# Up of the next pair ahead of the down of a pair, and the second set of weight slots filled from the last expert

### What is the reference?

```python
scores = jax.nn.sigmoid(xf @ gate_w.T)
biased = scores + expert_bias
_, sel = jax.lax.top_k(biased, TOP_K)
top_scores = jnp.take_along_axis(scores, sel, axis=-1)

def body(acc, ew):
    e, wu, wd = ew
    w_t = jnp.sum(jnp.where(sel == e, top_scores, 0.0), axis=-1)
    xe = xf * w_t[:, None]
    h = jnp.square(jax.nn.relu(xe @ wu.T))
    return (acc + h @ wd.T, None)
...
x = _layernorm(x + _L0_attn_ref(...), axis=-1)
x = _layernorm(x + _L0_ffn_ref(...), axis=-1)
```

### What was edited?

- Order on TensorE: up(0), up(1), down(0), up(2), down(1) and so on, in place of up(0), down(0), up(1), down(1). VectorE squares pair n before it copies out the results of pair n-1.
- The pairs of experts 0 to 3 are numbered from the front and those of experts 4 to 7 from the back, so that the empty pairs lie between them. The list takes them in turn: 0, 22, 1, 21, ...; even places of the list use set 0, odd places set 1.
- Expert 7 is loaded into set 1 by plain transfers, as expert 0 is into set 0: two quarters are issued ahead of the routing tables, two right after the gathers of the first two pairs. Experts 0 and 7 get at least one pair each.
- In the GpSimd queue the rows of pairs 0 to 3 are gathered ahead of the first indirect weight load. After that each turn issues the up quarters of pair n, the gather of pair n+1 and the down quarters of pair n-1.
- The index table of the rows is made before that of the weights. Each engine's local `wait(...)` is written out as `eng.wait_ge(*at(...))`, the same wait.

The diff, cut to its core:

```diff
-ORDER = [0] + [u for i in range(1, SPLIT) for u in (i, SPLIT + i - 1)]
-NLIST = len(ORDER)
+ORDER = [u for i in range(SPLIT) for u in (i, NPAIR - 1 - i)][:NPAIR]
 assert sorted(ORDER) == list(range(NPAIR))
-FIRST = [2 * _n for _n in range(NLIST + 1)]
-SET = [int(u >= SPLIT) for u in ORDER]
-TURN = [u - SPLIT * int(u >= SPLIT) for u in ORDER]
+FIRST = [2 * _n for _n in range(NPAIR + 1)]
+NLIST = NPAIR
...
-            wait("v_tab", "hot")
+            eng.wait_ge(*at("v_tab", "hot"))
+            eng.wait_ge(*at("v_tab", "tok"))
+            T_.matmul(P[0][:, 64:64 + NBLK], TOK[:, :], ONEHOT[:, :], start=True, stop=True
+                      ).then_inc(*up("p_count", 2))
             T_.matmul(P[6][:, 16:16 + NBLK], c("erow"), ONEHOT[:, :], start=True, stop=True
                       ).then_inc(*up("p_count", 1))
-            wait("v_tab", "tok")
-            T_.matmul(P[0][:, 64:64 + NBLK], TOK[:, :], ONEHOT[:, :], start=True, stop=True
-                      ).then_inc(*up("p_count", 2))
...
             def weights(n, quarter):
-                q = 4 * SET[n] + quarter
-                eng.wait_ge(wsem[q], 64 * (TURN[n] + 1))
+                q = 4 * (n % 2) + quarter
+                eng.wait_ge(wsem[q], 16 + 64 * (n // 2))
                 return SLOT[q]
...
-            def up_group(n):
-
-                wait("a_xt", FIRST[n + 1] - 1)
-                for j in range(HC // 2):
-                    if j % 4 == 0:
-                        w = weights(n, j // 4).rearrange("p (k m) -> p k m", k=KC)
+            def up_half(n, half):
+
+                if half == 0:
+                    eng.wait_ge(*at("a_xt", FIRST[n + 1] - 1))
+                w = weights(n, half).rearrange("p (k m) -> p k m", k=KC)
+                for j in range(4 * half, 4 * half + 4):
                     if j >= 4:
-                        wait("a_relu", n, j - 4)
+                        eng.wait_ge(*at("a_relu", n, j - 4))
                     elif n > 0:
-                        wait("a_relu", n - 1, HC // 2 - 4 + j)
+                        eng.wait_ge(*at("a_relu", n - 1, HC // 2 - 4 + j))
                     for hb in (2 * j, 2 * j + 1):
...
             for blk in range(2):
                 rows_t(blk)
-            for n in range(NLIST):
-                up_group(n)
+
+            for n in range(NLIST + 1):
+                if n < NLIST:
+                    up_half(n, 0)
+                    up_half(n, 1)
                 for half in range(2):
                     if n + 1 < NLIST:
                         rows_t(FIRST[n + 1] + half)
-                    if half == 0:
-                        wait("v_h", n, HC // 2 - 1)
-                    down_half(n, half)
+                    if n > 0:
+                        if half == 0:
+                            eng.wait_ge(*at("v_h", n - 1, HC // 2 - 1))
+                        down_half(n - 1, half)
...
-            V.memset(GROUP[:, 0:1], 2048.0).then_inc(*up("v_set", 2))
-            wait("v_set", 1)
+            V.memset(EX[:, 16:17], float(NPAIR)).then_inc(*up("v_set", 2))
...
-            for n in range(NLIST):
-                squares(n)
+            for n in range(NLIST + 1):
+                if n < NLIST:
+                    squares(n)
                 for half in range(2):
                     for b in range(2):
-                        rows_out(n, half, b)
+                        if n > 0:
+                            rows_out(n - 1, half, b)
...
-            def preload(quarter):
-
-                G.dma_start(SLOT[quarter].rearrange("p (k c) -> p k c", k=4),
-                            wx_d[512 * quarter:512 * quarter + 512, :].rearrange("(k p) c -> p k c", p=128)
-                            ).then_inc(sem["d_pre"], 16)
+            def preload(which, quarter):
+
+                q, row = 4 * which + quarter, 2048 * (7 * which) + 512 * quarter
+                G.dma_start(SLOT[q].rearrange("p (k c) -> p k c", k=4),
+                            wx_d[row:row + 512, :].rearrange("(k p) c -> p k c", p=128)
+                            ).then_inc(wsem[q], 16)
 
             def load(n, quarter):
 
-                q = 4 * SET[n] + quarter
-                if TURN[n] > 0:
-                    m = ORDER.index(ORDER[n] - 1)
-                    wait(*(("p_up", m, 3), ("p_up", m, 7), ("p_dn", m, 1, 0), ("p_dn", m, 1, 1))[quarter])
+                q = 4 * (n % 2) + quarter
+                eng.wait_ge(*at(*(("p_up", n - 2, 3), ("p_up", n - 2, 7), ("p_dn", n - 2, 1, 0),
+                       ("p_dn", n - 2, 1, 1))[quarter]))
...
-            wait("p_r", LAST, KC - 1)
+            eng.wait_ge(*at("p_r", LAST, KC - 1))
             for quarter in range(3):
-                preload(quarter)
-            wait("p_wo", LAST, 3)
-            preload(3)
-            eng.wait_ge(sem["d_pre"], 64)
-            wait("v_tab", "widx")
-            load(0, 0)
-            wait("v_tab", "idx")
+                preload(0, quarter)
+            eng.wait_ge(*at("p_wo", LAST, 3))
+            preload(0, 3)
+            preload(1, 0)
+            eng.wait_ge(*at("p_round", LAST, 7))
+            preload(1, 1)
+            eng.wait_ge(*at("v_tab", "idx"))
             eng.wait_ge(sem["d_x1"], 16 * 16)
-            gather(0)
-            load(0, 1)
-            gather(1)
-            load(0, 2)
-            load(0, 3)
-            for quarter in range(4):
+            for n in range(2):
+                gather(n)
+            eng.wait_ge(*at("p_tok", LAST))
+            preload(1, 2)
+            eng.wait_ge(*at("v_o", LAST, KC - 1))
+            preload(1, 3)
+            for n in range(2, 4):
+                gather(n)
+            eng.wait_ge(*at("v_tab", "widx"))
+            for quarter in range(2):
                 load(2, quarter)
-            gather(2)
-            for quarter in range(4):
-                load(1, quarter)
-            for n in range(3, NLIST):
-                gather(n)
-                for quarter in range(4):
-                    load(n, quarter)
-            wait("p_xt", NBLK - 1)
-            wait("p_up", NLIST - 1, HC // 2 - 1)
+            for n in range(3, NLIST + 1):
+                if n < NLIST:
+                    load(n, 0)
+                    load(n, 1)
+                if n + 1 < NLIST:
+                    gather(n + 1)
+                load(n - 1, 2)
+                load(n - 1, 3)
...
-    put("k256", 256 * np.arange(8)[None, :])
-    put("lt", np.tril(np.ones((NE, NE)), -1).reshape(1, -1))
+    over = np.tile(256 * np.arange(8), (NE, 1))
+    over[[0, NE - 1], 0] = -1
+    put("k256", over.reshape(1, -1))
+    lt = np.zeros((NE, NE + 1))
+    for e in range(NE):
+        if e < NE // 2:
+            lt[e, 0:e] = 1
+        else:
+            lt[e, e:NE] = -1
+            lt[e, NE] = 1
+    put("lt", lt.reshape(1, -1))
```

More of the change, by code:

```diff
@@ L228, in gate_round @@
                 j, half = divmod(m, 2)
-                wait("a_x1", t, j)
+                eng.wait_ge(*at("a_x1", t, j))
                 for i in range(4):
@@ L254, in tokens @@
             def tokens(t):
-                wait("v_hot", t, "s")
+                eng.wait_ge(*at("v_hot", t, "s"))
                 for i in range(8):
@@ L305, in stats @@
             def stats(t):
-                wait("v_o", t, KC - 1)
-                wait("a_osq", t, KC - 1)
+                eng.wait_ge(*at("v_o", t, KC - 1))
+                eng.wait_ge(*at("a_osq", t, KC - 1))
                 if t == 1:
@@ L331, in _ @@
             attention(0)
-            wait("v_acc", "b", KC - 1)
-            wait("v_set", 0)
+            eng.wait_ge(*at("v_acc", "b", KC - 1))
+            eng.wait_ge(*at("v_set", 0))
             for n in range(2):
@@ L338, in _ @@
             ins.then_inc(*up("p_setup"))
-            wait("v_wo", KC - 1)
-            wait("a_cvec")
+            eng.wait_ge(*at("v_wo", KC - 1))
+            eng.wait_ge(*at("a_cvec"))
             for t in range(1, NT):
@@ L379, in rows_t @@
                 if blk >= 1:
-                    wait("a_xt", blk - 1)
+                    eng.wait_ge(*at("a_xt", blk - 1))
                 for k in range(KC):
@@ L512, in norm0 @@
             def norm0(t):
-                wait("p_stat", t)
+                eng.wait_ge(*at("p_stat", t))
                 V.tensor_scalar(MEAN, view(U[0], 0, [2, 4]), 1.0 / C, None, ALU.mult
@@ L657, in add_tokens @@
             def add_tokens(t):
-                wait("p_tok", t)
+                eng.wait_ge(*at("p_tok", t))
                 if t == 1:
@@ L672, in _ @@
                 mixes(0, kc, "kv")
-            wait("a_dec")
+            eng.wait_ge(*at("a_dec"))
             for mc in range(KC):
@@ L717, in _ @@
                             ).then_inc(*up("v_tab", "over"))
-            wait("v_tab", "over")
+            eng.wait_ge(*at("v_tab", "over"))
             V.tensor_reduce(ex(PAIRS), K8, AX.X, ALU.add).then_inc(*up("v_tab", "pairs"))
-            wait("v_tab", "pairs")
-            V.tensor_tensor(K8, view(EX, PAIRS, [0, 8], [1, 8]),
```

(32 more changed lines are left out.)

331 lines of the change are left out of this document (161 added, 170 removed).

### What did one profiled run look like?

How to read it: one execution, slowest core, us unless ns; L and a number is a source line. 1 busy time by engine, 2 the same in 40 slices (tenths; PEclk the granted TensorE clock), 3 DMA queues, 4 the chain that set the end, 5 groups by cost and what they waited for, 6 DMA issues and landing times.

```text
span 1423.8 us, 18438 instructions; the slowest of 8 cores (1347.7 to 1423.8 us)
## 1 busy us (share of the span) xinstructions
PE 1047.3 (74%) x6554; PEld 647.8 (45%) x6629; DVE 533.6 (37%) x1077; ACT 322.4 (23%) x499; POOL 559.4 (39%) x516
## 2 busy tenths in 40 slices
PE   0444878688888624699879988889879889999800
PEld 0111334445444512366546665556656555556500
DVE  4296948759475230111111111121111111112277
ACT  0000133242432400121212122122212121112156
POOL 3112401304011037445535555555545555552074
PEclk9877989889899656799989999999999999999955
DMA  9911021211014926979951899499931129510477
GB/s 247 180 59 60 1 75 57 77 45 45 17 44 88 183 41 108 180 111 190 178 108 31 145 188 176 84 164 184 179 81 31 31 53 171 103 31 16 148 218 254
DMA packets 77611, 156.01 MB, mean 110 GB/s; under 512 B 39632, under 2 KB 39760, under 8 KB 76368
## 3 DMA queue, kind: packets, MB, share of 16 engines
q0 software_dynamic: 62976, 106.68, 43.2%
q1 hardware_dynamic: 14544, 48.13, 9.9%
HBM read 463.56 MB, written 24.64 MB: 343 GB/s over the span
## 4 chain that ended last, share of the span: by engine, by line
PE 53%; issue 13%; DMA 12%; DVE 11%; ACT 4%; POOL 3%; another core or an unknown queue 2%; DVEq 0%; ACTq 0%; POOLq 0%; SPq 0%
PE U L414 21%; PE U L403 20%; DMA F<-x,IDX 7%; PE U L222 6%; DMA W<-wk 3%; DVE W L465 3%; PE U L326 2%; PE U L242 2%; DMA W<-wx,F 2%; POOL W L1111 2%; ACT W L927 1%; DVE W L474 1%; POOL W L1044 1%; PE U L382 1%
## 5 line engine op out<-in xcount | busy, mean ns | idle before, releaser
L1044 POOL DMA_INDIRECT W<-wx,F x368 | 367.6, 999 | 403.1 <-PE U L414 168.2
L414 PE MATMUL U<-W,F 128*128 128x512 bf16 x1426 | 344.7, 401 | 54.3 <-DVE F L795 52.4
L403 PE MATMUL U<-F,W 128*128 128x256 bf16 x2944 | 340.6, 276 | 41.3 <-issue 30.3
L403 PEld LDWEIGHTS U<-F,W 128*128 128x128 bf16 x2944 | 289.6, 99 | 93.6 <-issue 53.5
L222 PE MATMUL U<-F,W 128*128 128x512 bf16 x875 | 209.3, 398 | 68.2 <-DMA W<-wk 41.7
L414 PEld LDWEIGHTS U<-W,F 128*128 128x128 bf16 x1472 | 148.5, 102 | 234.0 <-issue 86.6
L795 DVE TENSOR_TENSOR F<-F 128x512 bf16<-128x512 bf16 x184 | 78.3, 426 | 349.2 <-ACT F L970 293.8
L970 ACT ACTIVATE F<-U 128x512 bf16<-128x512 f32 x184 | 107.2, 596 | 442.7 <-PE U L403 355.4
L803 DVE CAST F<-U 128x512 bf16<-128x512 f32 x92 | 63.6, 691 | 336.4 <-PE U L414 314.5
L222 PEld LDWEIGHTS U<-F,W 128*128 128x128 bf16 x896 | 90.6, 101 | 179.0 <-issue 86.3
L1020 POOL TENSOR_TENSOR W<-F 128x512 f32<-128x512 f32 x40 | 52.3, 1313 | 259.7 <-DVE F L442 178.4
(11 more groups left out here) (141 smaller groups left out, 593.7 us busy)
## 6 DMA issues: line engine op xcount, KB each, us to landing
y<-F SPq DMA_DIRECT2D x46, 256.0 KB
F<-xt SPq DMA_DIRECT2D x5, 2052.0 KB, 11.0
W<-xr SPq DMA_DIRECT2D x16, 512.0 KB, 3.6
W<-wx POOLq DMA_DIRECT2D x4, 2048.0 KB, 34.7
out<-W SPq DMA_DIRECT2D x16, 512.0 KB
W<-wx,F POOLq DMA_INDIRECT x368
W<-wo SPq DMA_DIRECT2D x1, 4096.0 KB, 33.7
x<-W SPq DMA_DIRECT2D x16, 256.0 KB, 2.1
```

The lines of the kernel that those rows point to most:

```text
L403: ins = T_.matmul(P[j % 4][:, 256 * (hb % 2):256 * (hb % 2) + 256], w[:, k, (hb % 8) * 128:(hb % 8 + 1) * 128], XTT[n % 2][:, k, :], start ...
L414: ins = T_.matmul(P[down_bank(n, half, b)], HT[n % 2][:, k, b * 128:(b + 1) * 128], w[:, k, :], start=(k == 0), stop=(k == HC - 1))
L1044: G.indirect_dma_start(SLOT[q][:, k * 2048:(k + 1) * 2048], None, wx_d, bass.IndirectOffsetOnAxis(WIDX[:, col:col + 1], 0), bounds_check=L ...
```

### How long did it take before?

| What | Before |
|---|---|
| Time, median of 3 runs | 1433.36 us (1431.79 to 1442.18) |
| Profiled execution, its own time | 1425.33 us |
| Span of the slowest core (core 2) | 1423.8 us |
| Spans of cores 0 to 3 | 1400.4, 1408.4, 1423.8, 1420.1 us |
| Spans of cores 4 to 7 | 1374.9, 1368.7, 1347.7, 1367.0 us |
| Busy on core 2: PE, DVE, ACT, POOL | 74%, 37%, 23%, 39% |
| Chain that ended last: up matmuls (L403), down matmuls (L414) | 20%, 21% |

### What was expected?

The prediction took TensorE to bound the experts, with gaps of three kinds. Gains of 48 + 25 + 20 + 25 = 118 us, less 6 us, led to a forecast of 1321 us, range 1288 to 1365 us.

### Faster or slower?

The edit saved 9.4% of the run time.

| What | Before | After |
|---|---|---|
| Time, median of 4 runs | 1432.57 us (1429.18 to 1442.18) | 1306.49 us (1296.86 to 1429.06) |
| Ratio | | 0.906, 95% interval 0.8948 to 0.9173 |
| Span of the slowest core | 1423.8 us (core 2) | 1295.3 us (core 1) |
| Spans of cores 0 to 3 | 1400.4, 1408.4, 1423.8, 1420.1 us | 1286.3, 1295.3, 1269.7, 1294.1 us |
| Spans of cores 4 to 7 | 1374.9, 1368.7, 1347.7, 1367.0 us | 1278.3, 1274.8, 1273.9, 1267.0 us |

The changed kernel is faster by 126 us in the medians. (The 1429.06 us belongs to a run in which one die was granted a clock of 0.77 to 0.79 where the other had 0.90 to 0.91; the ratio leaves it out. A fifth execution, which the median does not count, took 1345.8 us.)

The account below looks back on a forecast made before the run.

Parts of the forecast that it names:

- Down matmuls waiting for squares: Expert pairs: 50.6 us in 19 waits should vanish nearly whole with the next pair's ups in between; 48 us counted.
- A lower clock behind each such gap: First 31 down matmuls after a gap take 8.54 instead of 6.85 us; 1.7 us for 15 pairs, 25 us.
- Rows and weights in the queue: Waits behind weight loads, 15.2 and 9.3 us: earlier gathers and loading 8 experts instead of 9 gain 20 of 24.5 us.
- the 10 us counted at the start: Second pair's up waits for set 1's load; PE busy only 16.66 of 27 us, so 10 us lost.
- The start, 25 us: Start of the experts: 10 us from the second pair's wait, 15 us from moving traffic ahead of the tables.
- 15 of 27 us: Before the second pair's wait, slow matmuls lose some 27 us; moving part of the traffic ahead of the tables returns 15.
- Less 6 us for shorter pairs and slow early ups: Taken off the gains: less time to load an expert, and up(0), up(1) back to back while instructions arrive slowly.
- The rival: Slow issue hits both early ups, six later loads cost PE 20 us each: about 1455 us; slower by over 1%: 0.02.

### Why was the prediction right, and what it had not seen?

The main cause of the 126 us is that TensorE (PE) hardly stops inside the expert stage any more. From the first up matmul to the last result copied out the stage took 816.4 us before (533.41 to 1349.77 us, core 2) and takes 687.6 us now (534.69 to 1222.31 us, core 1). In it PE stood idle 116.7 us before and 18.5 us now, 98 us less. Four waits account for it: down matmuls for the squares of their own pair (52.4 us before, none now), matmuls that come late though no wait is shown ("issue": 38.1 and 15.2 us), rows of later pairs (15.2 us and none) and weights (9.3 us and none). The other 31 us is clock: PE was busy 699.7 us before and 669.1 us now with the same matmuls, at a mean granted clock of 0.93 and 0.99. The last stage is unchanged; the spans of the whole kernel differ by 128.5 us.

**Why the start was slow was not seen.** The prediction put the late matmuls at the start of the experts down to the traffic of weights. The trace of the kernel before has something else beside them: GpSimd issues 38 indirect transfers without a pause, and PE falls to lone matmuls until 4 us after the last (core 2, start us, us, instruction, idle before it).

```profile
520.03 1.06 POOL L1044 DMA_INDIRECT W<-wx,F  x1 [53.27 <-DVE TOK L767]
...
567.97 0.96 POOL L1056 DMA_INDIRECT F<-x,IDX  x1 [0.30 <-issue]
```

```profile
533.41 8.43 PE L403 MATMUL U<-F,W 128*128 128x256 bf16 x62 [1.37 <-ACT F L977]
541.99 0.49 PE L403 MATMUL U<-F,W 128*128 128x256 bf16 x3 [0.15 <-issue]
...
568.12 0.37 PE L403 MATMUL U<-F,W 128*128 128x256 bf16 x1 [1.73 <-issue]
...
573.03 6.03 PE L403 MATMUL U<-F,W 128*128 128x256 bf16 x34 [0.32 <-issue]
```

On core 5, on the other die, the same run goes on to 56 issues (519.40 to 590.11 us) and the 128 up matmuls run in one piece of 16.80 us. In the changed kernel expert 7 comes by plain transfers, the first run has 8 indirect issues, GpSimd then waits 16.1 us, and no late matmul is left at the start. With the new loads alone 5.3 us of issue waits are left there (core 1); with the new order alone, which keeps the old queue, there are 28.2 us (core 5). And with all 18 issues of a turn joined, 3 matmuls in 4 us were read both while nothing was moved and while 214 GB/s were. So the runs of issues fit where traffic does not; no kernel was run in which only the run at the start is broken up.

**That it needs both halves of the change was not seen.** The prediction added up the new order and the new loads as separate gains. With the new loads alone the kernel took 1459.8 us (before 1430.22 us), with the new order alone 1614.52 us (before 1424.55 us), together 1306.49 us (before 1432.57 us). What joins them is how GpSimd's indirect issues fall. With the loads alone 14 of them came in one run of 17.5 us. With the order alone 14 came in 17.3 us, on top of up matmuls, and rows came late besides, since their gathers stand behind loads that wait for a down that is now later. In the changed kernel the longest run of the steady part has 10 (12.3 us), because its down quarters must wait for a down that the new order has moved behind an up. Two tests, in both directions, show that this is causal. Two waits that break up the run, added to the loads alone, turned a loss of 30 us against the kernel before of the same round into a gain of 57 us (1360.73 against 1418.02 us). One wait that joins all 18 issues, added to the changed kernel, gave 1678.55 us, set by cores 4 to 7, while cores 0 to 3 stayed at 1292 to 1302 us. The changed kernel was not timed on the chip of these two tests; that these four cores keep its pace stands in for it.

Point by point:

- *Down matmuls waiting for squares, 50.6 us from 560 us on, vanish nearly whole.* Right: none is left. For the cores of the other die it was smaller from the start (24.4 to 28.8 us on cores 4 to 7).
- *A lower clock behind each such gap, 25 us.* Right in size, but it does not take the new order. The first down half of a pair went from 8.54 us (31 matmuls recorded) to 6.91 us (32). From the fifth block on (636.63 us before; 614.14 us after, where one more up, 14.2 us, is already done) until the last result is copied out, the stage got shorter by 713.1 - 608.2 - 14.2 = 90.7 us. Of these, 49.3 us are waits for squares and 15.2 us waits for rows. Issue waits hardly changed there (16.8 and 15.2 us). PE's busy time for the same matmuls fell by some 22 us (630.5 us before; 592.8 us after, and 15.3 us for the up and the transposes already done), at a granted clock of 0.95 and 1.00. With the new loads alone, in the old order, the gap ahead of the down matmuls was at most 1.9 us in place of up to 3.6 us on cores 0 to 3, and behind such a gap no first down half took longer than 7.07 us (32 matmuls), where the kernel before took 8.75 us in more than half of the pairs of cores 0 and 1. Why the gap is shorter there was not looked into. The Trainium skill, in "TensorE: Matmul & The Clock Gate", Part 1, says that the default state is the throttled one and that activity releases it. This agrees with the trace of the loads alone, in which the granted clock went from 1.00 to 0.50 across lone matmuls and back to 1.00 with dense ones.
- *Rows and weights in the queue, 20 us of 24.5.* The 15.2 us for rows went. The 9.3 us for weights went too, but it is the same wait as the 10 us counted at the start, so the 4.8 us counted for it here were counted twice. The wait for the very first rows, behind the quarters of expert 7 loaded ahead of the tables, was left out; it grew from 8.1 to 13.9 us. As the index table of the rows is ready sooner, the experts begin only 1.3 us later. Leaving those quarters until after the first gathers gave 1313.85 us: the wait only moves to the rows of a later pair.
- *The start, 25 us.* Too small, and by another cause. Up and down of two pairs took 533.41 to 636.63 us, 103.2 us; the same work plus one up took 534.69 to 614.14 us, so 79.5 - 14.2 = 65.3 us without it: 38 us. The late issue there vanished whole, where the prediction gave back 15 of 27 us.
- *Less 6 us for shorter pairs and slow early ups.* Neither came: in the changed kernel PE waits nowhere for weights, and on cores 1 and 3 it has no issue wait before 640 us.
- *The rival: late issue hits the early ups, and new waits eat the gain, 1455 us.* It did not come in the changed kernel, and late issue is more than a thing of the start: one added wait on GpSimd brings it to every pair, at 1678.55 us.

Less the 6 us, the forecast sum was 112 us against 126 us measured. The start was 13 us too small and the 6 us did not come; the 4.8 us counted twice went the other way. The squares and the rows were right, the clock in size. That no run of 14 issues arose in the changed kernel was luck as far as the prediction goes: it weighed nothing of the kind, and either half of the change alone ended outside its range.

Not settled is what the runs of issues take away from PE. The profile shows no semaphore that PE waits for there. Lone matmuls begin after a similar number of matmuls rather than after a fixed time: some 63 after the first issue of the run with up matmuls (8 us), some 71 with down and transpose matmuls (16 us), some 80 at the start of the kernel before, where PE first waited for rows (22 us). The Trainium skill, in "Runtime: NRT & Kernel Launch", Instruction fetch mechanics, says that the sequencer fetches its next block through its own DMA queue while it executes, and calls the cost mostly hidden. If late fetches are what the issue waits are, they are far from hidden here, up to 277.3 us on a core.

### What carries over to other kernels?

Read "issue" waits of TensorE (idle time for which the profile shows no wait) by die, and lay them beside the timeline of GpSimd, at the start of a stage too. Long unbroken runs of indirect issues, even of transfers that move nothing, can cost more than all data waits, and a wait that breaks up a run can make a kernel faster. Do not add up gains of two edits that share a queue: an order of matmuls also decides when the queue is released. Before a wait from a table of waits and an idle time from a window are summed, see whether they are the same wait.

### What did the runs show of the hardware that was not expected?

- Nearly all issue waits lie on one die of a chip (at most 5.4 us were read on a core of the other), and which one differs by chip: cores 0 to 3 on the first, with the kernel before and with the new loads; cores 4 to 7 on the second, with all four kernels profiled there. The joined kernel takes 1291.7 us on core 1 and 1657.6 us on core 5.
- Fourteen or more indirect issues on GpSimd without a pause (about 1.25 us each) make many matmuls on that die come 0.7 to 2.9 us apart, from 8 to 22 us into the run until 3 to 6 us after it. They do so while the DMA engines stand at a share of 0.05 as well as at 1.06. In the changed kernel, with ten in a row, core 1 has 27 such gaps between 640 and 1180 us, 14.7 us together, the longest 1.2 us.
- In 2 us at a granted clock of 0.50 PE ran 12 matmuls of 128x256, at 1.00 it ran 21.
